# Graph layer on one Trainium2 core: where the input's columns for the residual are loaded

## What was changed

Nine of the ten column loads stood in the edge stage, one ahead of each of the first nine calls of `two`, and the tenth behind the table rows of group 1. Now all ten stand in the last stage: the load of group g-1 behind the table rows of group g, the tenth at the end. The wait of SyncE for the clears and the stores of h moves with them from ahead of `two(1)` to the start of the last stage. Each group has a semaphore of its own, and the residual of a group waits for it.

```diff
--- before.py
+++ after.py
@@ -243,8 +243,7 @@
 
         agg0_in = [sem(f"agg0_in{i}") for i in range(FA_SLOTS)]
         agg1_in = [sem(f"agg1_in{i}") for i in range(FB_SLOTS)]
-        xT_in = sem("xT_in")
-        xT_last = sem("xT_last")
+        xT_in = [sem(f"xT_in{i}") for i in range(N_GROUPS)]
         added = sem("added")
         f_step = sem("f_step")
         fnrm_ready = sem("fnrm_ready")
@@ -435,30 +434,29 @@
 
             for s in range(2, 4):
                 distances(s, s % 2)
-            sp.wait_ge(h_ready, N_GROUPS)
-            sp.wait_ge(env_out, 16)
+            with sp.Fori(1, N_SUPER // 2 - 1) as it:
+                two(it)
+            two(N_SUPER // 2 - 1, more=False)
+
+            for i in range(N_TAB):
+                sp.wait_ge(scat[i], 16 * N_SUPER * 8 // N_TAB)
+            sp.wait_ge(sum_ready, 2 * N_CHUNK)
+
+            def columns(g):
+                sp.dma_start(xT_g[g], xT[g].rearrange("p (k n) -> p k n", k=2)).then_inc(xT_in[g], 16)
+
             sp.wait_ge(zeroed, 16 * (N_TAB + (N_TAB - 1) * N_GROUPS))
             for i in range(SLOTS):
                 sp.wait_ge(h_out[i], 16 * SLOT_USES[i])
-            for g in range(N_GROUPS - 1):
-                sp.dma_start(xT_g[g], xT[g].rearrange("p (k n) -> p k n", k=2)).then_inc(xT_in, 16)
-                two(g + 1)
-            with sp.Fori(N_GROUPS, N_SUPER // 2 - 1) as it:
-                two(it)
-            two(N_SUPER // 2 - 1, more=False)
-
-            for i in range(N_TAB):
-                sp.wait_ge(scat[i], 16 * N_SUPER * 8 // N_TAB)
-            sp.wait_ge(sum_ready, 2 * N_CHUNK)
-
+            sp.wait_ge(tgt_ready, N_SUPER)
             for g in range(N_GROUPS):
                 wait_past(sp, yT_ready, g - FA_SLOTS + 1)
                 sp.dma_start(fa[g % FA_SLOTS], agg_v[0][g]).then_inc(agg0_in[g % FA_SLOTS], 16)
                 wait_past(sp, added, g - FB_SLOTS + 1)
                 sp.dma_start(fb[g % FB_SLOTS], agg_v[1][g]).then_inc(agg1_in[g % FB_SLOTS], 16)
-                if g == 1:
-                    sp.wait_ge(tgt_ready, N_SUPER)
-                    sp.dma_start(xT_g[N_GROUPS - 1], xT[N_GROUPS - 1].rearrange("p (k n) -> p k n", k=2)).then_inc(xT_last, 16)
+                if g >= 1:
+                    columns(g - 1)
+            columns(N_GROUPS - 1)
             sp.wait_ge(stored, 16 * N_GROUPS)
 
 
@@ -1096,10 +1094,7 @@
                 V.tensor_tensor(outT[g % 3], outT[g % 3], sigT[g % 2], ALU.mult).then_inc(pT_ready, 1)
 
             def residual(g):
-                if g == 0:
-                    ve.wait_ge(xT_in, 16 * (N_GROUPS - 1))
-                if g == N_GROUPS - 1:
-                    ve.wait_ge(xT_last, 16)
+                ve.wait_ge(xT_in[g], 16)
                 ve.wait_ge(pT_ready, g + 1)
                 V.tensor_tensor(xT_g[g], xT_g[g], outT[g % 3], ALU.add).then_inc(res_ready, 1)
```

More of the change, by code:

```diff
@@ L437, in _ @@
                 distances(s, s % 2)
-            sp.wait_ge(h_ready, N_GROUPS)
-            sp.wait_ge(env_out, 16)
-            sp.wait_ge(zeroed, 16 * (N_TAB + (N_TAB - 1) * N_GROUPS))
-            for i in range(SLOTS):
-                sp.wait_ge(h_out[i], 16 * SLOT_USES[i])
-            for g in range(N_GROUPS - 1):
-                sp.dma_start(xT_g[g], xT[g].rearrange("p (k n) -> p k n", k=2)).then_inc(xT_in, 16)
-                two(g + 1)
-            with sp.Fori(N_GROUPS, N_SUPER // 2 - 1) as it:
+            with sp.Fori(1, N_SUPER // 2 - 1) as it:
                 two(it)
@@ L452, in _ @@
             sp.wait_ge(sum_ready, 2 * N_CHUNK)
+            def columns(g):
+                sp.dma_start(xT_g[g], xT[g].rearrange("p (k n) -> p k n", k=2)).then_inc(xT_in[g], 16)
+            sp.wait_ge(zeroed, 16 * (N_TAB + (N_TAB - 1) * N_GROUPS))
+            for i in range(SLOTS):
+                sp.wait_ge(h_out[i], 16 * SLOT_USES[i])
+            sp.wait_ge(tgt_ready, N_SUPER)
             for g in range(N_GROUPS):
```

## The computation

```python
h = relu(layernorm(x))                          # no scale, no shift
env = 0.5 * (cos(d * pi / 10) + 1) * (d < 10)   # d: edge_weight
r = exp(-0.5 * ((d[:, None] - centers) / (abs(widths) + 1e-5)) ** 2) * env[:, None]
r = silu(r @ rbf_w1 + rbf_b1) @ rbf_w2 + rbf_b2
W = silu(r @ filt_w1 + filt_b1)
W = silu(W @ filt_w2 + filt_b2) @ filt_w3 + filt_b3
msg = (h[dst] @ node_w + node_b) * W
g = h + segment_sum(msg, src, 6250)
out = layernorm(g) * ln_g + ln_b
result = x + out * sigmoid(out @ gate_w + gate_b)
```

## Where the time went without the edit

| | us or share |
|---|---|
| median of the runs | 2772.41 |
| time of the profiled execution | 2769.81 |
| its span | 2767.9 |
| PE busy | 2263.1 (82%) |
| POOL busy | 2042.4 (74%) |
| DVE busy | 1762.7 (64%) |
| ACT busy | 1637.4 (59%) |
| chain that ended last: issue | 37% |
| chain that ended last: POOL | 28% |
| chain that ended last: PE | 13% |
| chain that ended last: DMA | 11% |

### Its profile

How to read it: one execution, slowest core, us unless ns; L and a number is a source line. 1 busy time by engine, 2 the same in 40 slices (tenths; PEclk the granted TensorE clock), 3 DMA queues, 4 the chain that set the end, 5 groups by cost and what they waited for, 6 DMA issues and landing times.

```text
span 2767.9 us, 44319 instructions
## 1 busy us (share of the span) xinstructions
PE 2263.1 (82%) x11396; PEld 1771.0 (64%) x11396; DVE 1762.7 (64%) x4487; ACT 1637.4 (59%) x2694; POOL 2042.4 (74%) x1601
## 2 busy tenths in 40 slices
PE   5888878878888888888888888888888888888736
PEld 4666666666667666666766666666676666666523
DVE  5566656656666766766666666666666667666546
ACT  5756556556556556656666566565565566566345
POOL 0277777788888888888888888888888888888720
PEclk9988888988888888888888888888888888888868
DMA  7877666666666666666666666666666666665563
GB/s 249 242 137 131 138 131 131 137 124 123 123 122 124 124 124 124 123 122 123 125 123 124 121 123 125 123 123 123 122 124 124 123 124 122 123 125 111 93 190 123
DMA packets 253163, 364.43 MB, mean 132 GB/s; under 512 B 65616, under 2 KB 167312, under 8 KB 253136
## 3 DMA queue, kind: packets, MB, share of 16 engines
q0 software_dynamic: 153504, 218.99, 46.6%
q1 hardware_dynamic: 97696, 138.11, 17.3%
q10 hardware_dynamic: 1936, 7.01, 0.6%
HBM read 234.32 MB, written 129.64 MB: 131 GB/s over the span
## 4 chain that ended last, share of the span: by engine, by line
issue 37%; POOL 28%; PE 13%; DMA 11%; ACT 5%; DVE 3%; POOLq 1%; SPq 1%; ACTq 0%; DVEq 0%
POOL agg L516 15%; POOL work L496 13%; DMA agg<-work,target 7%; PE z3a L805 3%; PE z L757 3%; PE z3b L805 2%; DMA work<-env_d 2%; PE z2a L770 1%; DMA work<-hn_tab,dst_c 1%; DMA x_sb<-x 1%; ACT L579 1%; ACT work L646 1%; PE z2b L770 1%; ACT work L579 1%; PE cps L793 1%
## 5 line engine op out<-in xcount | busy, mean ns | idle before, releaser
L516 POOL DMA_INDIRECT agg<-work,target x784 | 1244.9, 1588 | 258.4 <-issue 231.1
L496 POOL DMA_INDIRECT work<-hn_tab,dst_c x784 | 782.9, 999 | 316.6 <-issue 234.9
L770 PE MATMUL z2a<-a_p,w_p 64*128 64x512 f32 x588 | 241.5, 527 | 373.7 <-DVE a_p L1005 369.9
L805 PE MATMUL z3a<-a_p,f_p 128*128 128x512 f32 x1176 | 481.3, 557 | 0.0
L992 DVE TENSOR_TENSOR target<-is_dup,src_c 128x8 int32<-128x8 f32 x98 | 16.4, 167 | 620.8 <-DMA agg<-work,target 620.8
L805 PEld LDWEIGHTS z3a<-a_p,f_p 128*128 128x128 f32 x1176 | 288.0, 252 | 190.0 <-issue 133.4
L770 PEld LDWEIGHTS z2a<-a_p,w_p 64*128 64x128 f32 x588 | 119.9, 234 | 421.1 <-DVE a_p L1005 389.9
L629 ACT ACTIVATE a_p<-z2a,b_sb 128x512 fp32r<-128x512 f32 x196 | 135.0, 689 | 372.9 <-PE z2a L770 372.3
L822 PE MATMUL wa<-f_p,a_p 128*128 128x256 f32 x2352 | 353.2, 296 | 0.0
L822 PE MATMUL wb<-f_p,a_p 128*128 128x256 f32 x2352 | 351.7, 295 | 0.0
L805 PE MATMUL z3b<-a_p,f_p 128*128 128x512 f32 x1176 | 313.6, 403 | 0.0
(11 more groups left out here) (166 smaller groups left out, 4040.7 us busy)
## 6 DMA issues: line engine op xcount, KB each, us to landing
src_r_all<-src_rows SPq DMA_DIRECT2D x196, 256.0 KB
work<-dist SPq DMA_DIRECT2D x196, 128.0 KB
work<-env_d SPq DMA_DIRECT2D x196, 128.0 KB
work<-agg SPq DMA_DIRECT2D x20, 640.0 KB, 5.2
work<-hn_tab,dst_c POOLq DMA_INDIRECT x784, 3.7
agg<-work,target POOLq DMA_INDIRECT x784, 4.0
x_sb<-x SPq DMA_DIRECT2D x10, 640.0 KB, 6.2
agg<-own SPq DMA_DIRECT2D x10, 640.0 KB, 4.4
```

The lines of the kernel that those rows point to most:

```text
L496: pool.indirect_dma_start(out=hn_g[q][j // 2][:, (j % 2) * HID:(j % 2 + 1) * HID], out_offset=None, in_=hn_tab, in_offset=bass.IndirectOff ...
L516: pool.indirect_dma_start(out=agg[i], out_offset=bass.IndirectOffsetOnAxis(ap=target[q][:, j:j + 1], axis=0), in_=summed[q][j // 2][:, (j ...
L770: i = nc.tensor.matmul(z2[m][:], w23_p[wi][part, m * P:(m + 1) * P], a1_p[q][ai][part, :], start=term == 0, stop=term == 2)
L805: i = nc.tensor.matmul(z3[m][:], f2_p[wi][:, kk, m * P:(m + 1) * P], a2_p[c1][ai][:, kk, :], start=kk + term == 0, stop=kk + term == 3)
```

## On the chip

New time over old: 0.9942, so faster.

With the change the kernel takes 2755.71 us (median of 4 runs, 2754.21 to 2758.87), against 2772.45 us before (4 runs, 2770.73 to 2774.09): a ratio of 0.9942, 95% interval 0.9929 to 0.9954, or 16.7 us less. The execution that was profiled took 2754.21 us.

What follows compares the result with a forecast made beforehand. The prediction took the edge stage to be bound by GpSimd's chain of gathers and scatters, with PE behind it. It summed 2772.4 - 9 (loads) - 6 (wait) + 2 (last stage) = 2759.4 us, predicting 2759.5, range 2752 to 2768.

Steps and rivals of the forecast that it cites:

- The price of the loads: Edge stage: each 640 KB column load shares DMA engines with the chain's scatters and costs about 1.0 us; nine, 9 us.
- The wait at the start: Start of edge stage: with indices there early, first scatter starts near 140.5 instead of 146.39, 6 us less.
- The last stage: Last stage: loads ahead of the rows of groups 3 and 4 may delay them 1 to 2 us; 2 us taken back.
- The two waits at its start: Start of last stage: waits for table rows, 5.09 and 6.29 us, stay; first column load takes the old tenth's place.
- The strongest rival: Last stage: ten loads, about 1.7 us each, hold up every group's table rows, give back 17 us, end at 2774.4 us.

## Review

### Why the prediction was right, and where its terms were not

**The outcome.** The kernel became 16.7 us faster, 2755.71 after 2772.45 (ratio 0.9942, 0.9929 to 0.9954). The forecast was 2759.5 us in a range of 2752 to 2768. The main cause is that nine loads of 640 KB no longer run beside the chain of gathers and scatters that sets the pace of the edge stage. With the loads moved and SyncE's early wait kept as it was, the kernel took 2757.7 us against 2771.3 us before on the same chip: the loads cost 13.6 us (8.6 to 17.7 by the 95% interval). With the loads kept in the edge stage and only the wait moved, it took 2771.6 us, and nothing was gained.

**How a load costs time.** Scatters are issued every 3.19 us, alternately to two tables, and one waits for the landing of the last to its table. Before the change a scatter landed in 4.0 us (median); beside each of eight column loads one landed only after 6.1 to 8.2 us, and the step behind it was 3.76 to 5.84 us long, while the rest ran at full pace. A delay that stays within the time until the next scatter to that table is hidden: landings of 5.0 and 5.3 us left the step as it was, and one of 5.8 us lengthened it by 0.2. This fits the run with the same bytes in halves of 320 KB half a pair apart: 2759.4 us, only 1.7 us over the kernel without loads in the stage. Twice the bytes, in two loads back to back, cost 29.8 us. That is close to twice 13.6 and shows no threshold by itself. The halves do: one of each pair stood in the place of the whole load, and together the pairs cost some 1.7 us, an eighth of 13.6. The threshold between 5.3 and 5.8 us is read from one trace; no run moved it.

**The price of the loads: right mechanism, too small a term.** It was taken as 9 us, 1.0 us each, from five pairs of superchunks between 278 and 539 us that took 52.2 us instead of 51.2. It measured 13.6 us, and 13.5 us in the traces; 9 is just inside the interval of the runs. The five pairs had the smaller steps, 1.2 us over the usual one on average; the largest, 5.84 and 5.78 us, lay at 228 and 543 us, outside the stretch, and one of 4.77 us at 176. The first load cost in another way: the index load issued behind it was followed by its gather 4.2 us later (140.88 to 145.08), with no column load ahead 2.2 us later (140.81 to 142.96).

**The wait at the start: the term that was most wrong.** It was counted that, with the indices there early, the first scatter would start near 140.5 us, when the clears land, and save 6 us. It started at 142.4 us, 3.0 us earlier when counted from the first gather. With the wait alone put back the edge stage was 1.7 us longer, less than the 2.2 us between two kernels with the same edge stage, and the median was 2.0 us above that of the changed kernel (3.1 us, if each is taken against the runs of the kernel before beside it); so by the medians the wait was worth 2 to 3 us, which is not to be told from nothing. Two things were missed. The early release also sent the distance and envelope loads into the clears: the clears then landed after 9.1 us (median) instead of 6.9. With those loads held back and only the index load early, the first scatter came 34.2 us after the first gather instead of 36.7. And part of the 6 us was the column load ahead of the index load, which belongs to the loads: with the wait kept but no column load, it came after 37.3 us, against 39.7 before.

**The last stage: 2 us were taken back, and 0.4 measured.** It lasted 116.0 us before and 116.5 after; kernels whose last stages are the same as one of these two took up to 118.6, so the cost is not to be told from zero. The two waits at its start, 5.09 and 6.29 us before, were 5.17 and 6.28 after, as forecast, since the first column load took the place of the old tenth. The strongest rival, that the added loads would hold up the table rows and give back 17 us, described a real danger but not this order. With the ten loads ahead of all rows the last stage took 132.1 us and the kernel 2772.7: the same loads cost 15.6 us there. Behind the rows they ran in transfer time that nobody waited for.

**The sum.** Loads 13.6 instead of 9, the wait some 2 to 3 instead of 6, last stage 0.4 instead of 2. That the total came within 4 us is in part luck: the loads were priced too low and the wait too high, and the two errors nearly cancel. A difference of 1.0 us in the start of the first gather belongs to no part of the change. The long steps differ (3.76 to 6.33 us for the same 640 KB) because the scatter beside the load lands more or less late; the column loads themselves landed after 5.7 to 8.8 us there, and the longest steps go with the slowest of them. Why the same load lands so differently remains open; where in its step each load met the scatters was not varied by itself.

### What to carry to other kernels

Where a chain of small dependent DMAs sets the pace, a bulk load beside it costs what it pushes one landing past its slack (the time by which a landing may be late for nothing). Cut the load into pieces whose delay stays below the slack, or move it to a stage whose DMA engines have gaps, and there put it behind the transfers that are waited for. Price such a load by every long step in the timeline, not by a few periods. And when a wait is taken away, look at all that it held back: what it releases may run into the very transfers that the chain needs next.

### What the runs showed of the hardware

- Beside a load of 640 KB from SyncE, an indirect scatter from GpSimd that usually lands in 4.0 us landed in 6.1 to 8.2 us. In this chain a landing of up to 5.3 us cost nothing; later ones lengthened the step of 3.19 us, up to 5.84 us at 8.2.
- Halving a load did far more than halve its price: nine loads of 640 KB cost 13.6 us beside the scatter chain, the same bytes as 18 of 320 KB cost 1.7 us. Half of those bytes stood in the old places, so it is not the new places alone.
- Ten loads of 640 KB ahead of the table rows in the last stage delayed the first addition by 15.8 us, 1.6 us a load. In the edge stage the second of two back to back cost 1.8 us (29.8 less 13.6, over nine). Where nothing hides it, a load cost about the same in both places of this kernel.
